# Two of the next group's lower parts on POOL move ahead of the fourth tile's sum

**Profiler page.** How to read it: one execution, slowest core, us unless ns; L and a number is a source line. 1 busy time by engine, 2 the same in 40 slices (tenths; PEclk the granted TensorE clock), 3 DMA queues, 4 the chain that set the end, 5 groups by cost and what they waited for, 6 DMA issues and landing times.

```text
span 944.0 us, 14783 instructions
## 1 busy us (share of the span) xinstructions
PE 879.7 (93%) x4558; PEld 724.0 (77%) x4558; DVE 636.5 (67%) x1370; ACT 436.1 (46%) x829; POOL 390.0 (41%) x321
## 2 busy tenths in 40 slices
PE   4999999999999989999999987799999999998986
PEld 3788777877888667777877776688888888886865
DVE  6866976966966765666656587366665556564877
ACT  5235445245243142241222544366666666664564
POOL 1456557366454000000000000467777567762175
PEclk9999999999999999999999998799999999999998
DMA  8327977878558895568433889497888878787999
GB/s 302 113 92 263 333 253 263 318 261 312 212 194 332 343 340 217 200 235 288 150 112 120 331 333 274 102 234 138 148 148 165 202 145 164 149 132 179 360 190 212
DMA packets 87626, 209.03 MB, mean 221 GB/s; under 512 B 11496, under 2 KB 19944, under 8 KB 82432
## 3 DMA queue, kind: packets, MB, share of 16 engines
q1 hardware_dynamic: 62592, 162.29, 47.5%
q0 software_dynamic: 19360, 43.60, 25.2%
q10 hardware_dynamic: 5600, 2.20, 1.0%
HBM read 117.05 MB, written 91.01 MB: 220 GB/s over the span
## 4 chain that ended last, share of the span: by engine, by line
PE 47%; DVE 10%; issue 10%; ACT 4%; POOL 3%; DMA 2%; DVEq 0%; POOLq 0%; ACTq 0%
PE bank L1822 3%; PE bank L1807 3%; PE bank L1820 3%; PE bank L1821 3%; PE bank L1837 3%; PE bank L1578 3%; PE bank L1839 3%; PE bank L1838 3%; PE bank L1579 3%; PE bank L1580 3%; PE bank L1829 2%; PE bank L1573 2%; PE bank L1728 2%; PE bank L1729 2%; PE bank L1730 2%
## 5 line engine op out<-in xcount | busy, mean ns | idle before, releaser
L1527 POOL DMA_INDIRECT f_scratch<-ro,dst x71 | 112.5, 1585 | 56.9 <-issue 19.8
L1519 POOL DMA_INDIRECT xr<-n_scratch,ids x71 | 70.1, 987 | 75.8 <-issue 54.8
L1578 PE MATMUL bank<-wkv_hi,h_hi 128*128 128x512 f32 x248 | 97.2, 392 | 0.0
L1580 PE MATMUL bank<-wkv_hi,h_lo 128*128 128x512 f32 x248 | 96.6, 389 | 0.0
L1579 PE MATMUL bank<-wkv_lo,h_hi 128*128 128x512 f32 x248 | 96.5, 389 | 0.0
L1319 DVE TENSOR_TENSOR ro<-bank,b2b 128x512 f32<-128x512 f32 x71 | 49.2, 692 | 68.3 <-PE bank L1839 55.4
L1820 PE MATMUL bank<-we,x_hi 128*128 x284 | 86.0, 303 | 0.3 <-DVE x_lo L1299 0.3
L1822 PE MATMUL bank<-we,x_lo 128*128 x284 | 80.5, 283 | 0.0
L1821 PE MATMUL bank<-we,x_hi 128*128 x284 | 80.3, 283 | 0.0
L633 ACT ACTIVATE sq<-kb 128x512 f32<-128x512 f32 x32 | 20.3, 633 | 125.8 <-DVE kb L946 125.8
L1837 PE MATMUL bank<-we,g_hi 128*128 x142 | 56.8, 400 | 3.2 <-DVE g_lo L1311 2.3
(11 more groups left out here) (242 smaller groups left out, 2523.6 us busy)
## 6 DMA issues: line engine op xcount, KB each, us to landing
xg<-in_X SPq DMA_DIRECT2D x15, 1024.0 KB, 7.9
we<-expert_scratch SPq DMA_DIRECT2D x6, 2048.0 KB, 13.1
w_lo<-in_w SPq DMA_DIRECT2D x16, 512.0 KB, 5.3
expert_scratch<-w_hi SPq DMA_DIRECT2D x16, 512.0 KB, 2.9
expert_scratch<-w_lo SPq DMA_DIRECT2D x16, 512.0 KB, 4.2
q_scratch<-qh SPq DMA_DIRECT2D x8, 1024.0 KB, 3.9
q_scratch<-qb SPq DMA_DIRECT2D x8, 1024.0 KB, 6.1
q_hi<-q_scratch SPq DMA_DIRECT2D x8, 1024.0 KB, 4.8
```

What stands on the lines that cost most here:

```text
L1519: pool.indirect_dma_start(xr[u][:, :], None, n3_dram, bass.IndirectOffsetOnAxis(ids[:, i:i + 1], 0)).then_inc(row_in[u], 16)
L1527: pool.indirect_dma_start(f_dram, bass.IndirectOffsetOnAxis(dst[:, i:i + 1], 0), ro[i % NRO][:, :], None, compute_op=ALU.add).then_inc(r_s ...
L1578: pe.matmul(dst, hi(k), w_hi(k), start=(k == 0), stop=False)
L1580: last = pe.matmul(dst, lo(k), w_hi(k), start=False, stop=(k == KD - 1 and not more))
```

**Timings so far.**

- median of 3 runs: 949.71 us (947.07 to 954.91)
- the profiled execution: 945.85 us, span 944.0 us
- PE busy: 879.7 us (93%)
- DVE busy: 636.5 us (67%)
- ACT busy: 436.1 us (46%)
- POOL busy: 390.0 us (41%)

**Reference program.**

```python
x = x + layernorm(attn(layernorm(x)))
x = x + layernorm(ffn(layernorm(x)))

def attn(X):
    h = layernorm(X) * ln_w + ln_b
    Q, K, V = split(h @ W_in + b_in)          # 512 x 1536
    Q, K = rope_half(Q), rope_half(K)
    A = sum_over_tokens(K / norm(K) * V)      # one row for each sequence
    return (A * Q) @ W_out + b_out + X

def ffn(x):                                   # 8 experts, the best 2 for each token, and a shared one
    routed = sum(gate[e] * (gelu(x @ w1[e] + b1[e]) @ w2[e] + b2[e]) for e in top2(x @ gate_w))
    return routed + gelu(x @ sw1 + sb1) @ sw2 + sb2
```

**Patch.** POOL made all four lower parts of the next group after the fourth tile's sum. Now it makes the first two between the third and the fourth tile's sums, and the last two after the fourth. No instruction is added or left out.

```diff
-            def front_lo(f):
+            def front_lo(f, ks):
                 u = f % 2
-                for k in range(KD):
+                for k in ks:
                     pool.wait_ge(h_hi_done, KD * f + k + 1)
                     pool.tensor_tensor(h_lo[u][:, k, :], hb[k % 2][:, :], h_hi[u][:, k, :].bitcast(F32), ALU.subtract)\
                         .then_inc(h_split, 1)
...
                 accumulate(g, 2)
+                if g + 1 < NG:
+                    front_lo(g + 1, (0, 1))
                 accumulate(g, 3)
                 if g + 1 < NG:
-                    front_lo(g + 1)
+                    front_lo(g + 1, (2, 3))
                 q_times_sin(g)
```

**Predicted.** The prediction took TensorE to bound the first stage: 5.4 us of its waits for `qb` copies saved, nothing added, so 949.71 - 5.4 gives 944.3 us. It expected between 941 and 949.5 us.

**Outcome.** About level: a run takes 0.46% less time than it did.

| | before | after |
|---|---|---|
| median of 11 runs | 947.88 us (945.74 to 954.91) | 944.13 us (940.73 to 946.99) |
| ratio, 95% interval | | 0.9954 (0.9933 to 0.9975) |
| the profiled execution | 945.85 us, span 944.0 us | 946.99 us, span 945.2 us |

The kernel is faster by 0.46%, which is 4.4 us (0.9954 x 947.88 = 943.5), with an interval from 2.4 to 6.4 us. The profiled execution of after happens to be the slowest of its eleven, so its span cannot be set against that of before; its stages can. In the first stage, from the start of the first `qb` copy to the end of the last, before took 306.42 - 45.65 = 260.77 us and after 301.85 - 46.58 = 255.27 us: 5.50 us less. Behind it the profiled execution of after lost more than that, at a lower granted clock (0.95 against 0.97 from 305 to 600 us).

A forecast was written before the change was run, and what follows sets the result against it.

The forecast's parts named there:

- The delay from POOL to ScalarE to the bank of the query product: At a group boundary: first lower part starts 1.87 us earlier, so ScalarE's second `qb` copy ends near 121.8 us, before 122.60 us.
- That TensorE bounds the first stage: Between 20 and 340 us TensorE waits little; its largest wait is 5.4 us in seven waits for ScalarE's `qb` copies.
- That a boundary gains the whole 1.11 us that TensorE waited there, and that the `hb` waits stay: At the boundary shown, TensorE's whole 1.11 us idleness should go; the 4.1 us of `hb` waits stay.
- The sum of 5.4 us: First stage: TensorE's seven waits for `qb` copies, 5.4 us, all saved; nothing added to TensorE, later stages shift forward.
- The time of 944.3 us: Whole kernel: forecast time after the change, 949.71 us less 5.4 us.
- That the delayed fourth sum harms nothing: On POOL at each boundary: the fourth tile's sum, pushed back behind two lower parts, feeds nothing urgent.
- The strongest way to slower: POOL's wait for upper parts delays the fourth sum, stalling VectorE: 2 us in seven boundaries, about 964 us; slower by over 1%: 0.03.

**Why the time came out as predicted though the bottleneck was another.**

The main cause of the 4.4 us gained (ratio 0.9954, interval 0.9933 to 0.9975) is that POOL's first two lower parts release ScalarE sooner, and ScalarE with its copy `w_hi` of expert weights releases VectorE 1.47 us sooner in each middle group. (A group is counted from its first `qb` copy to that of the next; the five groups with this work on weights are the middle groups.) 0.63 us of that is lost again where VectorE and POOL work beside each other, and the group shown falls from 37.08 to 36.24 us. Over the first stage this makes 5.50 us in the traces. That VectorE's chain, and not TensorE's wait, sets the group is shown by the runs; that the 0.63 us comes from the two engines standing in each other's way is read from the traces and was not tried by itself. It fits that with `w_hi` copied 0.56 us sooner still VectorE's `w_lo` ended no earlier (7.85 against 7.86 us after the first `qb` copy).

- **The delay from POOL to ScalarE to the bank of the query product** was read rightly. The lower parts had begun 1.87 us after the third sum ended; now they begin at once, and ScalarE's second `qb` copy starts 4.54 us behind the first, where it had been 6.01 us and the prediction had it at about 4.1 us (121.1 - 116.98). The missing 0.4 us lies with POOL: its first two lower parts now begin beside VectorE's product of the fourth tile (115.52 to 117.03 us) and take 2.99 us, where they took 2.54 us before. TensorE's 5.4 us of waits for `qb` went to none.
- **That TensorE bounds the first stage** was the step that failed. TensorE waits there for the loop of VectorE, POOL and ScalarE. With its wait for `qb` taken away by ScalarE copying `qb` earlier, and POOL as before, a group stayed at 37.11 us. With 1.06 us of work taken from VectorE alone, and a wait for `qb` of 1.11 us left in place, it fell by 1.08 us. With the change and a wait for `qb` of up to 0.6 us put back, by ScalarE copying `w_hi` first, it stayed at 36.22 us.
- **That a boundary gains the whole 1.11 us that TensorE waited there, and that the `hb` waits stay**, failed with it. A middle group gained 0.82 to 0.87 us, and TensorE's `hb` waits rose from 4.1 to 6.4 us: TensorE was fed later than it could work, and its wait moved.
- **The sum of 5.4 us** came close to the 5.50 us of the stage by luck, for another reason than given. It added seven waits, of which four were about 1.1 and three about 0.3 us; the stage gained five times about 0.84 us and 0.67 and 0.62 us at its two ends. The gain does not follow the waits: at the second boundary, near 86 us, TensorE had waited only 0.30 us, and that group still fell by 0.83 us (from 80.05 to 116.98 us before, 36.93 us; from 80.31 to 116.41 us after, 36.10 us). In the group at the start VectorE waits for the `qb` copy in place of `w_hi`, and the same reckoning holds: from where it went idle to the subtraction that ends the rotation of `qb` it took 10.28 us before and 9.60 us after. The time of 944.3 us was closer to the measured 944.13 us than the gain was: it was reckoned from 949.71 us, a median of three runs, where eleven gave 947.88 us, and the kernel gained 4.4 us and not 5.4 us.
- **That the delayed fourth sum harms nothing** held. It ended 4.26 us after the first `qb` copy and not 1.98 us, and no wait for it shows.

The strongest way to slower, POOL standing before the next group's upper parts and holding VectorE's products back, did not come about. POOL had waited 2.6 us in seven waits for upper parts between 40 and 300 us before, and no such wait is left; VectorE's waits before its products stayed at 0.3 us.

**What to carry to other kernels.**

A wait of the busiest engine is worth its length only if that engine sets the pace: compare how long one round of the loop takes, and follow which engine is idle for the next one's work. Where TensorE waits a little at several places in each round, as here, taking one of them away can move the wait to another. A cheap test is to shorten the suspected engine's work by a known amount and see whether the round shortens by as much.

**What the runs showed of the hardware.**

In these traces VectorE and POOL worked one after the other where both read two operands from SBUF, and the time spent standing aside is counted as busy. VectorE's 128x1024 subtraction `w_lo` took 1.22 us alone, 1.67 us with the end of POOL's lower part beside it, 2.23 us when it started 0.56 us sooner, and 3.24 to 3.25 us beside POOL's `rsn`, the product of `qb` with the sine; VectorE's `rc`, the product with the cosine, took 1.21 us with POOL done and 3.42 us beside `rsn`. In the kernel before, `w_lo` began 0.24 us after `rsn` and ended at 127.89 us, 1.08 us after `rsn` did at 126.81 us; in the kernel after it was `rc` that ended 1.09 us after `rsn`. POOL stood aside in its turn: `rsn` took 2.41 us in the kernel before and 3.38 us in the kernel after, where it began 0.54 us after `w_lo`. Which of the two operations got in the way depended on the order, and by this reading an earlier `w_hi` was worth less than it came earlier. The Trainium skill, page "SBUF — State Buffer", says in the section "Who interferes with whom" that a VectorE instruction with two SBUF inputs contends with a GpSimd instruction that reads SBUF, and in the section "Summary: rules for kernel authors" that the second one to issue is blocked until the first finishes; the trace agrees (`w_lo` 3.25 us behind `rsn` and 1.22 us alone).

TensorE's granted clock fell to 0.50, its 1.2 GHz level, from 193 to 196 us in the run that copied `qb` early, after waits of 1.58 and 0.67 us, and the group took 38.64 us, about 1.5 us more than the undisturbed 37.11 us. The waits alone do not tell when it falls: one group earlier in that run waits of 1.59 and 0.67 us were followed by a clock of 1.00. From 46 to 49 us the clock was 0.50 in that run and in the one with VectorE's work shortened, after waits of 1.49 and 0.61 us and of 1.45 and 0.61 us; after waits of the same lengths it was 1.00 there in the kernels before and after.
